# Audio tower on one core: GpSimd keeps only the power and the shift of the norms, the tap sums become a tree, VectorE normalises the slots, and every engine gets a new order

### What does this kernel compute?

```python
# dynamic convolution: L = 250 rows remain
w   = tanh(einsum('blc,dck->bkdl', x[:, -L:], weights))
h   = sum_k(shifted_x[k] * w[k])
# attention (softmax over axis 1, mask above the diagonal), read divided by sqrt(128)
n   = layernorm(h)
h   = h + n + attention(n; Wk, bk, Wq, bq, Wv, bv)
# experts: the first best expert of each row
m   = layernorm(h)
e   = argmax(m @ Wg + bg)
out = h + relu(m @ W1[e] + b1[e]) @ W2[e] + b2[e]
# layernorm(v) = (v - mean) / sqrt(var + 1e-5)
```

### Which lines change?

GpSimd keeps the power (-0.5), and for the first norm the product of mean and factor; the addition of eps (both norms) and the negation of the first mean go to VectorE, the `1 + rstd` of the first norm to ScalarE. For the second norm no shift is made any more: the routed rows carry mean and rstd, and VectorE normalises a slot as `(row - mean) * rstd`, into four buffers in place of two; ScalarE no longer does. GpSimd adds taps 0 and 1, then 2 and 3, then both sums, where it added 1, 2 and 3 in turn. In the programs of VectorE, ScalarE, TensorE and GpSimd the calls of part 1 are put in another order.

```diff
-            def normal(mean, var, moments_ready, steps, rstd_ready, g):
-                pool.wait_ge(moments_ready, g.count(1, 1))
-                pool.tensor_tensor(var, var, eps_s[0:HALF, :], ALU.add).then_inc(steps, 1)
-                pool.tensor_tensor(mean, zero_s[0:HALF, :], mean, ALU.subtract).then_inc(steps, 1)
-                pool.wait_ge(steps, g.count(3, 1))
-                pool.tensor_tensor(var, var, power_s[0:HALF, :], ALU.pow).then_inc(steps, 1)
-                pool.wait_ge(steps, g.count(3, 3))
-                pool.tensor_tensor(mean, mean, var, ALU.mult).then_inc(rstd_ready, 1)
             def norm_h(g):
+                var = norm1[0:HALF, g.of(2), :, 1]
+                pool.wait_ge(spread1_ready, g.count(1, 1))
+                pool.tensor_tensor(var, var, power_s[0:HALF, :], ALU.pow).then_inc(rstd1_ready, 1)
+            def shift_h(g):
+                mean, rstd = norm1[0:HALF, g.of(2), :, 0], norm1[0:HALF, g.of(2), :, 1]
+                pool.wait_ge(mean1_ready, g.count(1, 1))
                 pool.wait_ge(rstd1_ready, g.count(1, 1))
-                pool.tensor_tensor(up1[0:HALF, g.of(2)], norm1[0:HALF, g.of(2), :, 1], one_s[0:HALF, :], ALU.add)\
-                    .then_inc(up1_ready, 1)
+                pool.tensor_tensor(mean, mean, rstd, ALU.mult).then_inc(shift1_ready, 1)
             def norm_h2(g):
+                var = rows[0:HALF, g.of(2), :, RSTD]
+                pool.wait_ge(spread2_ready, g.count(1, 1))
+                pool.tensor_tensor(var, var, power_s[0:HALF, :], ALU.pow).then_inc(rstd2_ready, 1)
+            def sum_taps(g, a, b):
+                if b == a + 1:
+                    pool.wait_ge(conv_mul, g.count(TAPS, b + 1))
+                else:
+                    pool.wait_ge(pool_sum, g.count(3, 2))
+                pool.tensor_tensor(prod[:, g.of(2), a], prod[:, g.of(2), a], prod[:, g.of(2), b], ALU.add)\
+                    .then_inc(pool_sum, 1)
...
+            def up_h(g):   # ScalarE
+                act.wait_ge(rstd1_ready, g.count(1, 1))
+                if g.at_least(2):
+                    act.wait_ge(hm_ready, g.count(1, -1))
+                act.activation(up1[0:HALF, g.of(2)], norm1[0:HALF, g.of(2), :, 1], ACT.Identity, bias=1.0)\
+                    .then_inc(up1_ready, 1)
...
+            def add_eps_h(g):   # VectorE; add_eps_h2 is the same on rows[..., RSTD]
+                dve.wait_ge(moments1_ready, g.count(1, 1))
+                var = norm1[0:HALF, g.of(2), :, 1]
+                dve.tensor_scalar(var, var, EPS, None, ALU.add).then_inc(spread1_ready, 1)
+            def negate_mean_h(g):
+                dve.wait_ge(moments1_ready, g.count(1, 1))
+                mean = norm1[0:HALF, g.of(2), :, 0]
+                dve.tensor_scalar(mean, mean, -1.0, None, ALU.mult).then_inc(mean1_ready, 1)
...
             def step2(t, s):   # ScalarE's normalisation of a slot goes, VectorE's comes first in its step
-                    act.activation(xs[:, j.of(2)], row[:, 0:D], ACT.Identity, bias=row[:, SHIFT:SHIFT + 1],
-                                   scale=row[:, RSTD:RSTD + 1]).then_inc(xs_ready, 1)
+                if in_slots(s, 0):
+                    j = t
+                    dve.wait_ge(slot_loaded[j.of(RING)], j.uses(RING, 16, 16))
+                    row = tl[:, j.of(RING)]
+                    dve.tensor_scalar(xs[:, j.of(XS)], row[:, 0:D], row[:, MEAN:MEAN + 1], row[:, RSTD:RSTD + 1],
+                                      ALU.subtract, ALU.mult).then_inc(xs_ready, 1)
...
             def step(t, s):   # VectorE, the end of a step of part 1
                 if in_groups(s, 4):
                     place_ranks(t + -4)
-                if in_groups(s, 1):
-                    add_tap5(t + -1)
+                if in_groups(s, 3):
+                    add_eps_h2(t + -3)
                 if in_groups(s, 4):
                     place_own(t + -4)
...
                 if in_groups(s, 1):
-                    add_tap6(t + -1)
+                    add_tap5(t + -1)
+                if in_groups(s, 0):
+                    mul(t, 0)
                 if in_groups(s, 4):
                     place_rows(t + -4)
                 if in_groups(s, 1):
-                    add_h(t + -1)
...
-                if in_groups(s, 0):
-                    mul(t, 0)
+                    add_tap6(t + -1)     # add_h of this group opens the next step
```

More of the change, by code:

```diff
@@ L69, in audio_tower @@
     ROW = D + 3
-    SHIFT, RSTD, TOKEN = D, D + 1, D + 2
+    MEAN, RSTD, TOKEN = D, D + 1, D + 2
     SLOTS = (N + E * 127) // 128
@@ L86, in audio_tower @@
     OUTS = 8
+    XS = 4
     x_rows = x.rearrange("b t c -> (b t) c")
@@ L128, in audio_tower @@
         b2_s = sb("b2_s", [128, E, D])
-        eps_s = sb("eps_s", [128, TILES])
         power_s = sb("power_s", [128, TILES])
-        zero_s = sb("zero_s", [128, TILES])
-        one_s = sb("one_s", [128, TILES])
         ramp = sb("ramp", [128, E])
@@ L198, in audio_tower @@
         tl = sb("tl", [128, RING, ROW])
-        xs = sb("xs", [128, 2, 128])
+        xs = sb("xs", [128, XS, 128])
         xsT = sb("xsT", [128, 2, 128])
@@ L247, in audio_tower @@
         moments1_ready = sem("moments1_ready")
-        norm1_steps = sem("norm1_steps")
+        spread1_ready = sem("spread1_ready")
+        mean1_ready = sem("mean1_ready")
+        shift1_ready = sem("shift1_ready")
         rstd1_ready = sem("rstd1_ready")
@@ L266, in audio_tower @@
         moments2_ready = sem("moments2_ready")
-        norm2_steps = sem("norm2_steps")
+        spread2_ready = sem("spread2_ready")
         rstd2_ready = sem("rstd2_ready")
@@ L310, in audio_tower @@
         WARM_UP = 12
-        CONSTS = 24
+        CONSTS = 21
         block = ctx.enter_context(nc.Block())
@@ L473, in _ @@
             pool.memset(onehot[:, :, TILES, :], 0.0).then_inc(consts_made, 1)
-            pool.memset(eps_s[:, :], EPS).then_inc(consts_made, 1)
             pool.memset(power_s[:, :], -0.5).then_inc(consts_made, 1)
-            pool.memset(zero_s[:, :], 0.0).then_inc(consts_made, 1)
-            pool.memset(one_s[:, :], 1.0).then_inc(consts_made, 1)
             pool.memset(mean_s[:, :], 1.0 / D).then_inc(consts_made, 1)
@@ L517, in norm_h @@
-            def norm_h(g):
-                normal(norm1[0:HALF, g.of(2), :, 0], norm1[0:HALF, g.of(2), :, 1], moments1_ready, norm1_steps,
-                       rstd1_ready, g)
-            def up_h(g):
+            def norm_h(g):
+                var = norm1[0:HALF, g.of(2), :, 1]
[4 more added lines that the diff above has]
+                pool.wait_ge(mean1_ready, g.count(1, 1))
@@ L541, in route @@
                     pool.wait_ge(token_written, g.count(1, 1))
-                    pool.wait_ge(rstd2_ready, g.count(1, 1))
                     pool.wait_ge(place_ready, g.count(1, 1))
@@ L582, in step @@
                 if in_groups(s, 5):
+                    route(t + -5, 1)
                     route(t + -5, 2)
@@ L586, in step @@
                     norm_h(t + -2)
+                    shift_h(t + -2)
                 if in_groups(s, 1):
-                    sum_tap(t + -1, 1)
-                if in_groups(s, 2):
-                    up_h(t + -2)
-                if in_groups(s, 1):
-                    sum_tap(t + -1, 2)
-                    sum_tap(t + -1, 3)
+                    sum_taps(t + -1, 0, 1)
+                    sum_taps(t + -1, 2, 3)
+                    sum_taps(t + -1, 0, 2)
                 if in_groups(s, 3):
@@ L597, in step @@
                     route(t + -4, 0)
-                    route(t + -4, 1)
             run_part1(step)
@@ L625, in tanh @@
                 act.activation(bank, bank, ACT.Tanh).then_inc(conv_tanh, 1)
+            def up_h(g):
[4 more added lines that the diff above has]
+                    .then_inc(up1_ready, 1)
             def normalize_h(g):
-                act.wait_ge(rstd1_ready, g.count(1, 1))
+                act.wait_ge(shift1_ready, g.count(1, 1))
                 if g.at_least(2):
@@ L728, in step @@
             def step(t, s):
+                if in_groups(s, 2):
+                    copy_y(t + -2)
+                if in_groups(s, 0):
+                    tanh(t, 1)
+                if s == 1:
+                    copy_turned_weights()
+                if in_groups(s, 0):
+                    tanh(t, 2)
                 if in_groups(s, -1):
@@ L735, in step @@
                     exps(t + -2, 1)
-                    scale_values(t + -2)
                 if in_groups(s, 0):
@@ L740, in step @@
                     copy_key_weights()
+                if in_groups(s, 2):
+                    scale_values(t + -2)
                 if in_groups(s, 0):
@@ L744, in step @@
                 if in_groups(s, 1):
+                    up_h(t + -1)
                     normalize_h(t + -1)
@@ L747, in step @@
                     tanh(t, 6)
-                if in_groups(s, 1):
-                    add_m(t + -1, 0)
-                    copy_mT(t + -1)
```

(79 more changed lines are left out.)

### What does the profiler show before the change?

The page is one execution under the profiler, slowest core; times in us unless marked ns, Lnnn a source line. Parts: engine busy times, 40 slices in busy tenths (PEclk is TensorE's granted clock), DMA queues, the critical chain, the costliest instruction groups (busy, mean ns, idle before and its releaser), DMA issues.

```text
span 351.4 us, 7014 instructions
## 1 busy us (share of the span) xinstructions
PE 315.5 (90%) x1711; PEld 226.1 (64%) x1711; DVE 274.5 (78%) x995; ACT 242.8 (69%) x713; POOL 257.7 (73%) x365
## 2 busy tenths in 40 slices
PE   7989999999999999999999988643999999999950
PEld 6446666666666666656656556442799999999940
DVE  0778899999999999999999997536577777777730
ACT  3667987887887887888887783631477777777720
POOL 4432858988988988988988987345777777777771
PEclk9999999999999999999999996895699999999995
DMA  5791011011011011011000000150136433333210
GB/s 144 227 301 34 1 30 54 17 51 55 17 51 54 18 53 52 16 54 53 9 31 23 10 31 22 37 125 16 52 94 159 110 101 100 102 100 86 61 38 0
DMA packets 28855, 22.77 MB, mean 65 GB/s; under 512 B 4243, under 2 KB 26390, under 8 KB 28688
## 3 DMA queue, kind: packets, MB, share of 16 engines
q1 hardware_dynamic: 24528, 14.03, 14.8%
q0 software_dynamic: 4288, 8.30, 7.1%
HBM read 13.42 MB, written 9.48 MB: 65 GB/s over the span
## 4 chain that ended last, share of the span: by engine, by line
PE 49%; POOL 23%; issue 9%; DVE 7%; ACT 5%; DMA 3%; SPq 1%; POOLq 0%; DVEq 0%; ACTq 0%
PE conv_bank L1150 8%; POOL routed L544 8%; POOL prod L536 5%; PE conv_bank L1273 5%; PE conv_bank L1300 4%; POOL norm L513 3%; POOL rows L513 3%; ACT m L632 3%; PE read_banks L1182 2%; PE read_banks L1273 2%; DVE prod L780 2%; PE y_bank L1173 2%; PE read_banks L1300 2%; PE conv_bank L1292 2%; PE y_bank L1192 2%
## 5 line engine op out<-in xcount | busy, mean ns | idle before, releaser
L1150 PE MATMUL conv_bank<-xT,tokw 128*128 128x500 f32 x224 | 108.3, 594 | 0.9 <-ACT xT L619 0.7
L571 POOL DMA_INDIRECT out_dram<-done_rows,tl x70 | 68.1, 973 | 22.6 <-issue 22.0
L780 DVE TENSOR_TENSOR prod<-conv_bank,xT 128x500 f32<-128x500 f32 x112 | 74.4, 667 | 7.0 <-ACT conv_bank L625 6.9
L544 POOL DMA_INDIRECT routed<-rows,row_at x64 | 63.7, 995 | 21.2 <-issue 20.9
L536 POOL TENSOR_TENSOR prod<-prod 128x500 f32<-128x500 f32 x48 | 60.2, 1254 | 9.6 <-DVE prod L780 7.0
L625 ACT ACTIVATE conv_bank<-conv_bank 128x500 f32<-128x500 f32 x112 | 62.2, 594 | 6.3 <-PE conv_bank L1150 6.1
L1150 PEld LDWEIGHTS conv_bank<-xT,tokw 128*128 128x128 f32 x224 | 37.7, 190 | 35.7 <-issue 21.9
L1023 DVE TENSOR_TENSOR res<-tl,b_s 128x128 f32<-128x128 f32 x70 | 20.5, 292 | 23.1 <-PE conv_bank L1273 9.0
L719 ACT ACTIVATE xs<-tl 128x128 f32<-128x128 f32 x70 | 33.8, 483 | 0.0
L632 ACT ACTIVATE m<-h_bank,norm 125x128 f32<-125x128 f32 x64 | 24.1, 457 | 9.1 <-POOL norm L515 9.1
L689 ACT ACTIVATE vs<-read_banks,rden 125x136 f32<-125x136 f32 x64 | 18.7, 375 | 14.4 <-DVE rden L864 14.4
(11 more groups left out here) (212 smaller groups left out, 781.4 us busy)
## 6 DMA issues: line engine op xcount, KB each, us to landing
tl<-routed SPq DMA_DIRECT2D x70, 65.5 KB, 1.9
x_in<-in_x_dram SPq DMA_DIRECT2D x16, 256.0 KB, 2.8
out_dram<-done_rows,tl POOLq DMA_INDIRECT x70, 2.3
w_s<-in_L_ffn_W_dram SPq DMA_DIRECT2D x1, 1024.0 KB, 6.2
w_s<-in_L_ffn_W_dram SPq DMA_DIRECT2D x2, 512.0 KB, 8.0
b_s<-in_L_ffn_b_dram SPq DMA_DIRECT2D x1, 1024.0 KB, 9.4
routed<-rows,row_at POOLq DMA_INDIRECT x64, 2.3
routed<-padding_rows SPq DMA_DIRECT2D x9, 65.5 KB
```

The lines of the kernel that those rows point to most:

```text
L544: pool.indirect_dma_start(out=routed, out_offset=bass.IndirectOffsetOnAxis(ap=row_at[:, g.of(2), j:j + 1], axis=0), in_=rows[:, g.of(2), j ...
L571: pool.indirect_dma_start(out=out_rows, out_offset=bass.IndirectOffsetOnAxis(ap=tl[:, j.of(RING), TOKEN:ROW].bitcast(UINT32), axis=0), in_ ...
L780: dve.tensor_tensor(prod[:, g.of(2), k].rearrange("p (b t) -> p b t", b=PER), w, xT[:, g.of(2), :, k:k + L], ALU.mult).then_inc(conv_mul, 1)
L1150: pe.matmul(bank_of_tap(g, k), tokw[:, k, :], xT[:, g.of(2), :, TAPS - 1:TX], start=True, stop=True).then_inc(conv_mm, 1)
```

### What were the times without the change?

| | us |
|---|---|
| median of 3 runs | 352.62 |
| lowest to highest | 352.19 to 352.66 |
| the profiled execution's own time | 353.15 |
| its span in the trace | 351.4 |
| busy: PE / DVE / ACT / POOL | 315.5 / 274.5 / 242.8 / 257.7 |
| mean granted TensorE clock | 0.952 |

### Did it help?

Change in run time: -1.4%.

The changed kernel took 348.47 us (median of four runs, 344.33 to 350.65) against 352.59 us; the ratio to the kernel before is 0.9857 (95% interval 0.9814 to 0.99), so it is faster by 1.4%. The prediction had said 345.0 us, in a range of 337 to 353. The profiled execution took 348.45 us, its span is 346.5 us.

A forecast was written before the change was run, and what follows sets the result against it. The prediction took GpSimd's chain to bound part 1 at 13.1 us a step, then VectorE at about 12.4; some 10 us saved over 14 steps, less about 2.5 for later slots, gave -7.5 us: 345.0 us, range 337 to 353.

The forecast's parts named there:

- GpSimd's chain bounds part 1, and the change takes 1.3 us from it: Part 1: GpSimd's unwaiting chain makes the 13.1 us step; moving eps additions and four small operations leaves it 11.8 us.
- VectorE's work becomes 12.4 us a step: Part 1: VectorE's 12.6 us a step gains three small operations, loses up to 0.8 us, and becomes about 12.4 us.
- The fifth tap's addition gave 0.8 us: Part 1, VectorE: this addition, 1467 ns, should lose up to 0.8 us once it no longer meets GpSimd's sums.
- the three new operations: Part 1, VectorE: three small operations added, put at 0.5 us together, under 0.22 each.
- VectorE then sets the step, at 12.4 us: Part 1: with GpSimd at 11.8 us, VectorE sets a step of about 12.4 us; 14 steps save some 10 us.
- The slots keep their rate, but start later for about 2.5 us: Slots: normalisation fits on VectorE, so the rate stays; the first slot waits behind VectorE's table, costing about 2.5 us.
- The sum: Whole kernel: some 10 us saved by the steps, about 2.5 us lost at the slots' start; -7.5 us.
- The danger named, that the fifth tap's addition stays long in its new place: Part 1: VectorE's step becomes 13.2 us or more; with late slots, about 357 us; slower was given 0.14.

### Why was the prediction right in its direction, and too large in its size?

**The main cause.** VectorE and GpSimd had been standing in each other's way. In each step of part 1 VectorE's addition of the fifth tap met GpSimd's tap sums and took 1.47 us instead of 0.67, and GpSimd's next small addition then met VectorE's and took 0.64 us instead of 0.2. The change puts VectorE's addition elsewhere, and the step of part 1 falls from 13.15 to 12.78 us. With that addition moved in the kernel before, behind the next group's first product and with the sixth tap's addition following it, the step fell to 12.83 us and the time to 347.78 us (ratio 0.9889); the whole change, at 0.9857, hardly betters it, and the 95% intervals of the two overlap. With only the two eps additions taken off GpSimd the step fell to 12.95 us (ratio 0.9953): VectorE then stood before the same sums with its new eps addition, which took 0.86 us. With both moves the step was 12.88 us, so relieving GpSimd added nothing to the moved addition, and 0.1 us of a step is left to the tree of tap sums and the new order elsewhere, which were not tested by themselves. The Trainium skill, "SBUF — State Buffer", section "SBUF: two separate sides", says that VectorE and GpSimd share one pair of ports, held for a whole instruction, that the loser blocks, and that a VectorE instruction with two SBUF inputs contends there with a GpSimd instruction that reads SBUF. The traces agree: VectorE's addition ended 0.5 us behind GpSimd's sums, GpSimd's eps addition 0.06 us behind VectorE's, and VectorE's products, which read one operand from PSUM, kept their 0.67 us beside GpSimd's sums.

**GpSimd's chain bounds part 1, and the change takes 1.3 us from it: only half right.** It ran without a wait, and after the change it waits 1.3 us a step for VectorE. But part of its 13.1 us was the time for which it stood behind VectorE: its eps addition went from 0.64 to 0.20 us when VectorE's addition was moved and GpSimd's program left as it was. A full engine need not be the cause of its own length.

**VectorE's work becomes 12.4 us a step: right.** Its busy share, 38.83 of 40 us, is 12.41 us of a step of 12.78. The fifth tap's addition gave 0.8 us, as forecast, and the three new operations take 0.51 us by the starts in the trace (0.28, 0.12 and 0.11), where 0.5 was put down.

**VectorE then sets the step, at 12.4 us: wrong, and this is the term that was mis-sized.** The step is 12.78 us, so 14 steps gave 5.5 us instead of 10. What sets it is TensorE's own work: with the fifth tap's addition left out, 0.67 us less on VectorE, the step stayed at 12.79 us; with one product of the attention's read left out, 0.47 us less on TensorE, it went only to 12.76, the length of a loop in which VectorE's row places release GpSimd's routing DMAs and tap sums, and these hold up VectorE; with both left out it fell to 12.32, which is 12.79 less the 0.47. The prediction saw TensorE at 39.5 of 40 us and passed it by. That busy share by itself could not have settled it, since TensorE showed nearly the same share in the kernel before, where the step could still fall by 0.37 us. The Trainium skill, "Perfetto Trace Analysis", section "Identifying the Most-Contended Engine", warns of judging TensorE by the busy share of its matmuls; these two kernels agree. An estimate from TensorE's starts in the trace, 12.4 us, was too low as well; leaving out work on one engine, on the other and on both told the limits apart.

**The slots keep their rate, but start later for about 2.5 us: right.** Both kernels make 24 stores in 30 us. From the end of VectorE's table to its first slot addition it now takes 3.06 us instead of 1.01, because the first slots are normalised behind the table: 2.05 us, where 2.5 was forecast, and of which 1.3 remain when idle transposes keep TensorE busy in the drain. With the tap addition or the eps additions moved and the normalisation left on ScalarE it stayed at 1.0 us.

**The sum: nearer than its terms.** The steps gave 5.5 us, the start ahead of them 0.6, the way from the last tap sum to the end of VectorE's table 0.7; the late slots cost 2.05; the slots themselves gave 0.2. That is 4.9 us of the span, where 7.5 was forecast. The steps alone fell 4.5 us short; 1.5 us of gains that nobody had put down and 0.45 us less for the late slots made up for part of it, and that is luck. Also left out of account is the clock in the drain: TensorE waits there, and its granted clock falls to half. Idle transposes in those waits took the changed kernel to 342.65 us (ratio 0.9708) and the kernel before to 348.91 (0.9919), with the steps of part 1 unchanged. The low clock held up both kernels, the changed one by about 1.1 us more.

**The danger named, that the fifth tap's addition stays long in its new place, did not come about:** it took 0.67 us there.

### What carries over to other kernels?

When two engines are full, look at whether one instruction of each is longer than its twin elsewhere in the trace; if they end together, move one of the pair before moving work off either engine. Before putting a price on the relief, work out the next limit, also for the engine that the trace shows as busy all the time, and test it by leaving out work on one engine, then on the other, then on both: two limits of almost the same length hide each other. And look at the granted clock wherever a pipeline drains into another stage.

### What did the runs show of the hardware that was not expected?

- An instruction of 125 x 4 elements on VectorE (adding eps) took 0.16 us undisturbed in the changed kernel and 0.86 us where it met GpSimd's tap sums, in the kernel before with only the eps additions moved: the size of an instruction says nothing of what it can wait for.
- GpSimd's own eps addition grew from 0.20 to 0.64 us beside VectorE's tap addition in the same way.
- 105 idle transposes of the identity in TensorE's waits took the changed kernel from 0.9857 to 0.9708 of the kernel before: as much again as the change itself. The mean granted clock differs between executions of one kernel too: with the tap addition moved, two at 0.96 took 346.65 and 346.84 us, two at 0.947 took 348.73 and 348.78; in which stretch it differed is not shown.
